# Moving the last expert's weight split behind GpSimd's last slot in an attention and mixture-of-experts kernel

## The chip, the cores and the metric

The kernel runs on the eight cores of one Trainium2 chip. Each core works on one of the eight sequences by itself, and no core talks to another. The metric is the device time in microseconds (us) of the slowest core, for one execution. The engines of a core are PE (matrix products), DVE (VectorE), ACT (ScalarE), POOL (GpSimd) and SP, which here only issues DMAs.

## What is computed

For each sequence `x` of 512 tokens by 128 channels, with six modulation vectors made from a conditioning vector `c`:

```python
h = layernorm(x) * (1 + ca) + sa
x = x + ga * attention(h)                  # 16 heads of 64, softmax over 512 keys
h = layernorm(x) * (1 + cb) + sb           # called u below
# feed-forward: 2 shared experts for every token, 8 routed ones of which the best 2 count
un = rmsnorm(u)
y_e = gelu(un @ W1[e] + b1[e]) @ W2[e] + b2[e]
scores = sigmoid(u @ centroids)
out = x + gb * (u + sum(y_shared) + sum over the top 2 of scores[e] / sum(scores) * y_e)
```

The kernel computes all ten experts for all tokens and multiplies each routed expert's result by a gate that is zero outside the best two.

## The kernel before, in words

**Precision by splitting.** PE gets its float32 operands in a rounded form (`F32R`). To keep the precision, each operand is split in two: a rounded part H and a remainder L = value - H. A product is three passes: H by H, L by H, H by L. So for every expert somebody has to make `w1H`, `w1L`, `w2H`, `w2L` from the raw weights. POOL does this in `split_step`, five instructions for each expert e, all 128 x 512: step 0 multiplies the raw W1 by the norm's gain (L747), step 1 rounds it (L749), step 2 makes the remainder by a subtraction (L751), steps 3 and 4 do the same for W2 (L753, L755). The experts 0 to 6 have buffers of their own (`w_early`), the experts 7, 8 and 9 use the attention's buffers `Q`, `KH` and `KL` (`w_late`), so that the last expert, 9, is split into the tile that the trace calls `t_KL`.

**Slots.** The main part is a hand-written order by slots. Every engine runs `for k in range(LAST)` with `LAST = 97`; in slot k each engine does what belongs to attention tile k (64 tiles: scores, softmax, transposition, products with V), with lags. What comes after the attention of a block of 128 tokens (a "quad"), is the tail: `tail_quad(k, offset)` gives the quad whose tail step is due. The last quad's steps count from slot `LAST_TAIL = 77`: slot 78 POOL makes `rstd2`; slot 81 POOL makes `rr`, `gu` and the new `x` (L777 to L781); slot 82 DVE makes `unq` (L667); slot 83 PE transposes it into `bank_yu` (L377); slot 84 ACT rounds it to `unH`; slot 85 DVE makes the remainder `unL` (L673); slot 86 PE multiplies by the centroids (L385); slot 87 DVE makes `neg_logit` (L678); slot 88 POOL raises e to it (L785, `score`, inside the sigmoid); slots 90 to 93 DVE makes the gates in `dve_route` (L692 to L706), and then counts `gate_ready`.

**Units.** The experts' work is cut in units `(expert, quarter of the hidden size, first token, tokens)`. In `pe_unit(u)` PE does the first product of unit u (L435, into `bank_s`, three passes) and then the second product of unit u - 4 (L460, three passes). Between the two, ACT applies gelu (L559) and rounds (L569, into `KH[:, 1]`, the trace's `t_KH`), and DVE subtracts to get the remainder (L713, into `KL[:, 1]`, the trace's `t_KL`): the second product of unit v waits until DVE has done L713 of unit v (semaphore `g_lo`). Units 0 to 32 stand in the slots by the table `A_AT`; the others follow behind the slots. The units 24 to 47 are the second half of the tokens (256 to 511) of the experts 0 to 5, and each needs the last two quads' `unL`. Expert 9 is in the units 60 to 67, the last ones.

**DVE's L713 and program order.** DVE works strictly in its written order: `dve_slot(k)` does the tail and route steps of slot k first, and then L713 of the unit before each unit of the slot.

**Gates.** Behind the first product of unit 31 PE waits for `gate_ready` of all four quads and transposes the gates (L441). ACT copies them, SP writes them to a DRAM tensor and reads them back spread over 128 partitions, eight DMAs. Then POOL multiplies the eight gate rows by the modulation gain (L1009, "its products with the gate rows") and later adds up the experts' sums (L1014).

**What sets POOL's place for a split.** `SPLIT_PLAN` lists ranges of slots; `SPLIT_SLOTS` is the flat list of 50 slots, and its i-th entry is the slot in which `split_step(pool, i)` is issued, behind the other POOL work of that slot:

```python
            if k in SPLIT_SLOTS:
                split_step(pool, SPLIT_SLOTS.index(k))
```

So expert 8 is split in the slots 68 to 72 and expert 9 in the slots 82, 84, 85, 86 and 87, between L781 (slot 81) and L785 (slot 88). In the slots 89 to 96 POOL has nothing to do.

Of the kernel before, what the change touches and what calls it, by code (L numbers as in the profile page):

```python
# [33 lines left out]
E = E_S + E_R  # L34
# [29 lines left out]
NU, NA = len(UNITS), E_HALVED * HT  # L64
NB = 2 * NA + 6
MOD_AT, MOD_STEP, WARM, KEEP_WARM = 3, 2, 16, 4
SPLIT_PLAN = ((9, 33), (34, 38), (39, 43), (44, 45), (46, 48), (49, 51), (52, 53), (54, 56), (68, 73), (82, 83), (84, 88))
SPLIT_SLOTS = [k for first, last in SPLIT_PLAN for k in range(first, last)]
COPY_BEHIND = (1, 2, 5)
FIRST_V_AT = (1, 2)  # L70
# [20 lines left out]
def chain(eng, sem):  # L91

    seen = [0]

    def link(ins):
        seen[0] += 1
        ins.then_inc(sem, 1)
        eng.wait_ge(sem, seen[0])

    return link  # L100


def program(nc, dram):
    with ExitStack() as ctx:
# [46 lines left out]
        def part(n):  # L151

            return PT[:, n // IT, n % IT, :]
# [4 lines left out]
        def weights(name, e):  # L158
            return w_early[name][:, e, :] if e < EARLY else w_late[e - EARLY][:, W_PARTS.index(name), :]
# [42 lines left out]
        def wait(eng, s, count):  # L202

            if count > 0:
                eng.wait_ge(s, count)
# [20 lines left out]
        def tail_quad(k, offset):  # L226

            if k == LAST_TAIL + offset:
                return QUADS - 1
            q, r = divmod(k - TAIL - offset, KQ)  # L230
            return q if r == 0 and 0 <= q < QUADS - 1 else None
# [506 lines left out]
        def split_step(pool, i):  # L738

            e, step = divmod(i, 5)  # L740
            w1, w2 = raw[:, e % RING_W, 0, :], raw[:, e % RING_W, 1, :]
            if e == EARLY and step == 0:
                pool.wait_ge(s_done, (QUADS - 1) * KQ)
            if step == 0:
                pool.wait_ge(expert_loaded[e % RING_W], 32 * (e // RING_W + 1))
                k = 0 if e < E_S else 1
                split_link(pool.tensor_scalar(w1, w1, g2[:, k:k + 1], 1.0, ALU.mult, ALU.mult))  # L747
            if step == 1:
                split_link(pool.tensor_scalar(weights("w1H", e), w1, 1.0, 0.0, ALU.mult, ALU.add))  # L749
            if step == 2:  # L750
                pool.tensor_tensor(weights("w1L", e), w1, weights("w1H", e), ALU.subtract).then_inc(w_split, 1)  # L751
            if step == 3:
                split_link(pool.tensor_scalar(weights("w2H", e), w2, 1.0, 0.0, ALU.mult, ALU.add))  # L753
            if step == 4:
                pool.tensor_tensor(weights("w2L", e), w2, weights("w2H", e), ALU.subtract).then_inc(w_split, 1)  # L755
# [3 lines left out]
        def split_link(ins):  # L759
            pool_links[0](ins)  # L760

        def pool_slot(pool, k):
            kt = k - 1
            if 0 <= kt < TILES:
                r = kt % RING_P
                pool.wait_ge(rden_done, kt + 1)
                pool.tensor_scalar(prob[:, r, :], prob[:, r, :], rden[:, r:r + 1], 1.0, ALU.mult, ALU.mult  # L767
                                   ).then_inc(p_scaled, 1)
            quad = tail_quad(k, 1)
            if quad is not None:  # L770
                pool.wait_ge(mv2_ready, quad + 1)
                pool_links[0](pool.tensor_scalar(rstd2[:], mv2[:, 1:2], EPS_LN, 1.0, ALU.add, ALU.mult))
                pool.tensor_tensor(rstd2[:], rstd2[:], minus_half[:], ALU.pow).then_inc(rstd2_ready, 1)
            quad = tail_quad(k, 4)
            if quad is not None:
                pool.wait_ge(ms_ready, quad + 1)
                pool_links[0](pool.tensor_scalar(rr[:], ms[:], C * EPS_RMS, 1.0, ALU.add, ALU.mult))  # L777
                pool.tensor_tensor(rr[:], rr[:], minus_half[:], ALU.pow).then_inc(rr_ready, 1)

                pool_links[0](pool.tensor_tensor(gu[:], uq[:], mod[:, 3, :], ALU.mult))  # L780
                pool.tensor_tensor(x[:, quad, :], xq[:], gu[:], ALU.add).then_inc(x_out, 1)  # L781
            quad = tail_quad(k, 11)
            if quad is not None:
                pool.wait_ge(logit_out, quad + 1)
                pool.tensor_tensor(score[:, quad, :], euler[:], neg_logit[:, quad, :], ALU.pow).then_inc(score_exp, 1)  # L785
            if k in SPLIT_SLOTS:
                split_step(pool, SPLIT_SLOTS.index(k))
# [189 lines left out]
        @block.gpsimd  # L977
        def _(pool):
            link = chain(pool, pool_chain)
            pool_links.append(link)  # L980
            link(pool.memset(ident[:], 0.0))
            pool.affine_select(out=ident[:], in_=ident[:], compare_op=ALU.not_equal, fill=1.0, base=0,
                               pattern=[[-1, P]], channel_multiplier=1).then_inc(const_ready, 1)
            link(pool.memset(minus_half[:], -0.5))
            def scaled(q):
                pool.wait_ge(h_ready, q + 1)
                pool.tensor_scalar(hTq[:, q, :], hT[:, q, :], float(DH) ** -0.5, 1.0, ALU.mult, ALU.mult
                                   ).then_inc(hq_ready, 1)

            for q in range(QUADS):  # L990
                if q == 1:
                    scaled(0)
                pool.wait_ge(mv_ready, q + 1)
                link(pool.tensor_scalar(rstd[:, q:q + 1], mv[:, q, 1:2], EPS_LN, 1.0, ALU.add, ALU.mult))
                pool.tensor_tensor(rstd[:, q:q + 1], rstd[:, q:q + 1], minus_half[:], ALU.pow).then_inc(rstd_ready, 1)

            for q in range(1, QUADS):
                scaled(q)
            link(pool.memset(lower[:], 1.0))

            pool.affine_select(out=lower[:], in_=lower[:], compare_op=ALU.is_gt, fill=0.0, base=0,
                               pattern=[[1, E_R], [-1, E_R]], channel_multiplier=0)
            pool.memset(euler[:], EULER)
            for k in range(LAST):
                pool_slot(pool, k)
            for s in range(1, SUMS):
                if s % 4 == 1:
                    pool.wait_ge(gate_loaded[s // 4], 64)
                pool.tensor_scalar(part(s), part(s), modT[:, 2:3], 1.0, ALU.mult, ALU.mult).then_inc(gate_out, 1)  # L1009
            for s in range(1, SUMS - 3):  # L1010

                pool.wait_ge(y_gated, s + 1)
                wait(pool, acc_done, s - 1)
                pool.tensor_tensor(acc, part(0) if s == 1 else acc, part(s), ALU.add).then_inc(acc_done, 1)  # L1014
# [30 lines left out]
```

## Time and profile before

| what | value |
|---|---|
| median of 3 runs | 209.2 us (209.16 to 209.47) |
| the profiled execution, its own time | 208.67 us |
| its span, slowest core (core 0) | 206.9 us |
| spans of the cores | 203.4 to 206.9 us |
| busy: PE, DVE, ACT, POOL | 95%, 74%, 79%, 61% of the span |
| mean granted TensorE clock, core 0 and core 6 | 0.977, 0.990 |

The span runs from the first to the last instruction of the slowest core; the execution's own time is 1.77 us more, for what lies around the span. All rows below are of core 0 unless they name another, and their times count from the start of that core's span.

### The profile page before, as it was taken

Reading aid. Unit: us, or ns where it says so; the run is one execution under the profiler, and the core shown is the slowest. Engines: PE = TensorE matmul, PEld = TensorE weight load, DVE = VectorE, ACT = ScalarE, POOL = GpSimd, SP = SyncE. Lnnn points to the kernel's source line nnn. Section 1 sums busy time; section 2 is a strip of 40 time slices with the busy share of each in tenths; the row PEclk is TensorE's granted clock in tenths of the full one; section 3 lists DMA queues with packets and bytes.
Section 4 is the critical chain, followed back from the end, with each engine's and each line's share of the span. In section 5 each row is a group of like instructions: output and inputs, shape, how many; then the busy total and the mean of one; then the engine's idle time right before and its main releaser. Section 6 shows DMA issues by size and latency. Waiting matters only on the chain.

```text
span 206.9 us, 4443 instructions; the slowest of 8 cores (203.4 to 206.9 us)
## 1 busy us (share of the span) xinstructions
PE 196.5 (95%) x1484; PEld 158.3 (77%) x1484; DVE 153.6 (74%) x390; ACT 164.4 (79%) x398; POOL 126.1 (61%) x177
## 2 busy tenths in 40 slices
PE   6697999999999999999999999999998999999993
PEld 6594667688578678578677778778898999888892
DVE  1269899999777669887788775645898865798472
ACT  2058789899799678899678986974997999888870
POOL 2312454899988867899778995487297000699000
PEclk9889999999999999999999999999999999888999
DMA  4850059235641204613021030000000028400001
GB/s 72 293 176 0 2 129 238 43 87 120 129 118 59 91 14 102 160 44 105 0 76 29 0 101 5 3 0 3 0 0 3 2 35 218 158 0 2 0 3 52
DMA packets 14023, 13.84 MB, mean 67 GB/s; under 512 B 1576, under 2 KB 10920, under 8 KB 14000
## 3 DMA queue, kind: packets, MB, share of 16 engines
q1 hardware_dynamic: 13424, 13.35, 24.6%
q8 instruction: 12, 0.20, 0.4%
q10 hardware_dynamic: 576, 0.20, 0.4%
q14 instruction: 11, 0.09, 0.1%
HBM read 10.12 MB, written 0.28 MB: 50 GB/s over the span
## 4 chain that ended last, share of the span: by engine, by line
PE 78%; DVE 10%; DMA 3%; ACT 3%; issue 2%; POOL 1%; SPq 0%; DVEq 0%; ACTq 0%
PE bank_o L412 13%; PE bank_s L316 13%; PE bank_t L330 12%; PE bank_s L435 11%; PE bank_t L460 6%; PE bank_qkv L272 4%; PE bank_yu L367 4%; DMA t_wk<-wkT_dram 3%; PE bank_qkv L299 3%; PE bank_s L460 2%; DVE t_KL L713 2%; PE bank_qkv L460 2%; PE bank_o L460 2%; DVE t_nmax L602 2%; PE bank_s L285 2%
## 5 line engine op out<-in xcount | busy, mean ns | idle before, releaser
L767 POOL TENSOR_SCALAR t_prob<-t_prob,t_rden 128x512 f32<-128x512 f32 x64 | 45.5, 714 | 23.2 <-DVE t_rden L615 21.6
L602 DVE TENSOR_REDUCE t_nmax<-bank_s 128x1 f32<-128x512 f32 x64 | 43.8, 685 | 10.7 <-PE bank_s L316 9.6
L500 ACT ACTIVATE t_prob<-bank_s,t_nmax 128x512 f32<-128x512 f32 x64 | 44.2, 691 | 5.9 <-DVE t_nmax L602 5.5
L515 ACT ACTIVATE t_PT<-bank_t 128x512 f32<-128x512 f32 x64 | 38.2, 599 | 9.2 <-PE bank_t L330 8.9
L330 PEld LDWEIGHTS bank_t<-t_ident,t_prob 128*128 128x128 f32 x256 | 31.0, 140 | 10.5 <-POOL t_prob L767 1.8
L330 PE MATMUL bank_t<-t_ident,t_prob 128*128 128x128 f32 x256 | 38.6, 274 | 0.0
L713 DVE TENSOR_TENSOR t_KL<-t_prob,t_KH 128x256 fp32r<-128x256 f32 (+1 forms) x54 | 29.6, 565 | 11.7 <-ACT t_KH L569 11.3
L316 PE MATMUL bank_s<-t_KH,t_Q 128*128 128x512 f32 x64 | 31.1, 486 | 1.3 <-DVE t_Q L577 0.9
L559 ACT ACTIVATE t_prob<-bank_s,t_b 128x256 f32<-128x256 f32 (+1 forms) x54 | 26.8, 497 | 5.9 <-PE bank_s L435 5.7
L412 PE MATMUL bank_o<-t_PT,t_V 128*64 128x256 f32 x256 | 31.2, 385 | 0.0
L316 PE MATMUL bank_s<-t_KL,t_Q 128*128 128x512 f32 x64 | 25.3, 396 | 0.0
L412 PEld LDWEIGHTS bank_o<-t_PT,t_V 128*64 128x64 f32 x256 | 17.0, 136 | 9.5 <-issue 2.0
L569 ACT ACTIVATE t_KH<-t_prob 128x256 fp32r<-128x256 f32 (+1 forms) x54 | 23.3, 432 | 0.0
L1009 POOL TENSOR_SCALAR t_PT<-t_PT,t_modT 128x512 f32<-128x512 f32 x8 | 7.1, 906 | 17.3 <-DMA t_PT<-gates 17.3
L316 PEld LDWEIGHTS bank_s<-t_KH,t_Q 128*128 128x128 f32 x64 | 12.3, 192 | 5.9 <-issue 3.1
L435 PE MATMUL bank_s<-t_unH,t_ew1H 128*128 128x256 f32 (+1 forms) x52 | 15.9, 306 | 0.0
L435 PE MATMUL bank_s<-t_unH,t_ew1L 128*128 128x256 f32 (+1 forms) x52 | 15.2, 293 | 0.0
L435 PE MATMUL bank_s<-t_unL,t_ew1H 128*128 128x256 f32 (+1 forms) x52 | 15.0, 289 | 0.0
L615 DVE RECIPROCAL t_rden<-t_den 128x1 f32<-128x1 f32 x64 | 10.0, 156 | 4.7 <-ACT t_prob L500 3.9
L500 ACT ACTIVATION_READ_ACCUMULATOR t_prob<-bank_s,t_nmax 128x1 f32 x64 | 13.0, 204 | 0.0
L316 PEld LDWEIGHTS bank_s<-t_KL,t_Q 128*128 128x128 f32 x64 | 12.2, 191 | 0.3 <-issue 0.2
L435 PEld LDWEIGHTS bank_s<-t_unH,t_ew1H 128*128 128x128 f32 x52 | 10.0, 192 | 0.2 <-ACT t_prob L559 0.2
(231 smaller groups left out, 446.5 us busy)
## 6 DMA issues: line engine op xcount, KB each, us to landing
t_raw<-w1r_dram SPq DMA_DIRECT2D x8, 256.0 KB, 2.8
t_raw<-w2r_dram SPq DMA_DIRECT2D x8, 256.0 KB, 4.2
t_PT<-gates SPq DMA_DIRECT2D x8, 256.0 KB, 6.7
t_KH<-t_KH SPq DMA_DIRECT2D x6, 256.0 KB, 3.1
t_KL<-t_KL SPq DMA_DIRECT2D x6, 256.0 KB, 4.0
t_wk<-wkT_dram SPq DMA_DIRECT2D x2, 256.0 KB, 7.0
t_wq<-wqT_dram SPq DMA_DIRECT2D x1, 512.0 KB, 8.4
t_wv<-wvT_dram SPq DMA_DIRECT2D x1, 512.0 KB, 9.6
```

The lines of the kernel that those rows point to most:

```text
L316: mm = pe.matmul(bank_s[k % RING_S][:], Q[:, par, slot, i * P:(i + 1) * P], part[:, par, slot, :], start=(part is KH), stop=(part is KL))
L330: mm = pe.transpose(bank_t[kt % RING_T][:, a * P:(a + 1) * P], prob[:, kt % RING_P, a * P:(a + 1) * P], ident[:])
L412: mm = pe.matmul(bank_o[HALF[m], cols], V[:, (g // GQ) % 2, g % GQ, a, :], PT[:, g % GQ, a, cols], start=(a == 0), stop=(a == IT - 1), til ...
L435: mm = pe.matmul(h_bank(u)[:, 0:n], weights(w, e)[:, h * P:(h + 1) * P], un[:, t0:t0 + n], start=(n_pass == 0), stop=(n_pass == 2))
L460: mm = pe.matmul(y_bank(s, t0)[:, t0:t0 + n], weights(w, e)[:, h * P:(h + 1) * P], g[:, v % RING_G, 0:n], start=bool(first and n_pass == 0 ...
L500: act.activation(prob[:, r, :], bank_s[k % RING_S][:], ACT.Exp, bias=nmax[:, r:r + 1], accum_out=den[:, r:r + 1]).then_inc(exp_done, 1)
L515: act.activation(PT[:, g % GQ, :, i * P:(i + 1) * P], bank_t[kt % RING_T][:].rearrange("p (a q) -> p a q", a=IT), ACT.Copy).then_inc(t_out, 1)
L559: act.activation(g_buffer(u), h_bank(u)[:, 0:n], ACT.Gelu, bias=b1[:, b:b + 1]).then_inc(g_ready, 1)
L569: act.activation(GH[:, v % RING_G, 0:n], g_buffer(v), ACT.Copy).then_inc(g_hi, 1)
L602: dve.tensor_reduce(nmax[:, r:r + 1], bank_s[k % RING_S][:], AX.X, ALU.max, negate=True).then_inc(max_done, 1)
L713: dve.tensor_tensor(GL[:, v % RING_G, 0:n], g_buffer(v), GH[:, v % RING_G, 0:n], ALU.subtract).then_inc(g_lo, 1)
L767: pool.tensor_scalar(prob[:, r, :], prob[:, r, :], rden[:, r:r + 1], 1.0, ALU.mult, ALU.mult).then_inc(p_scaled, 1)
```

## The change

The last two ranges of slots go out of the table, so that `SPLIT_SLOTS` has 45 entries, and the five steps of expert 9 (i = 45 to 49) are issued in a loop behind the slots:

```diff
-SPLIT_PLAN = ((9, 33), (34, 38), (39, 43), (44, 45), (46, 48), (49, 51), (52, 53), (54, 56), (68, 73), (82, 83), (84, 88))
+SPLIT_PLAN = ((9, 33), (34, 38), (39, 43), (44, 45), (46, 48), (49, 51), (52, 53), (54, 56), (68, 73))
@@ block.gpsimd
             for k in range(LAST):
                 pool_slot(pool, k)
+            for i in range(len(SPLIT_SLOTS), 5 * E):
+                split_step(pool, i)
             for s in range(1, SUMS):
                 if s % 4 == 1:
                     pool.wait_ge(gate_loaded[s // 4], 64)
```

Nothing else changes: PE, DVE, ACT and SP have the same instructions in the same order.

POOL's order at the end of its program, before, from the last quad's `rr` (slot 81) to the products with the gate rows (`t_KL` with `t_raw` is expert 9's split):

```order
L777 TENSOR_SCALAR t_rr<-t_ms 128x1
L778 TENSOR_TENSOR t_rr<-t_rr,t_minus_half 128x1
L780 TENSOR_TENSOR t_gu<-t_uq,t_mod 128x128
L781 TENSOR_TENSOR t_x<-t_xq,t_gu 128x128
L747 TENSOR_SCALAR t_raw<-t_raw,t_g 128x512
L749 TENSOR_SCALAR t_KL<-t_raw 128x512
L751 TENSOR_TENSOR t_KL<-t_raw,t_KL 128x512
L753 TENSOR_SCALAR t_KL<-t_raw 128x512
L755 TENSOR_TENSOR t_KL<-t_raw,t_KL 128x512
L785 TENSOR_TENSOR t_score<-t_euler,t_neg_logit 128x8
L1009 TENSOR_SCALAR t_PT<-t_PT,t_modT 128x512 x8
```

The same place in the changed kernel:

```order
L781 TENSOR_TENSOR t_x<-t_xq,t_gu 128x128
L785 TENSOR_TENSOR t_score<-t_euler,t_neg_logit 128x8
L747 TENSOR_SCALAR t_raw<-t_raw,t_g 128x512
L749 TENSOR_SCALAR t_KL<-t_raw 128x512
L751 TENSOR_TENSOR t_KL<-t_raw,t_KL 128x512
L753 TENSOR_SCALAR t_KL<-t_raw 128x512
L755 TENSOR_TENSOR t_KL<-t_raw,t_KL 128x512
L1011 TENSOR_SCALAR t_PT<-t_PT,t_modT 128x512 x8
```

The split's five instructions have moved behind the `score` instruction L785. L785 itself still waits for DVE's `neg_logit`.

DVE's order from the last quad's `unq` (slot 82) to the gates, the same before and after; L713 of the units 15 to 22 stands ahead of L692, that of the units 23 to 26 among L692 to L700:

```order
L667 TENSOR_SCALAR t_unq<-t_uq,t_rr 128x128
L668 RECIPROCAL t_inv<-t_rr 128x1
L713 TENSOR_TENSOR t_KL<-t_prob,t_KH 128x256 x4
L673 TENSOR_TENSOR t_unL<-bank_yu,t_unH 128x128
L713 TENSOR_TENSOR t_KL<-t_prob,t_KH 128x256 x2
L678 TENSOR_SCALAR t_neg_logit<-bank_yu,t_inv 128x8
L713 TENSOR_TENSOR t_KL<-t_prob,t_KH 128x256 x2
L692 TENSOR_SCALAR t_score<-t_score 128x8
L693 RECIPROCAL t_score<-t_score 128x8
L713 TENSOR_TENSOR t_KL<-t_prob,t_KH 128x256 x2
L695 TENSOR_REDUCE t_total<-t_score 128x1
L696 TENSOR_TENSOR t_higher<-t_score 128x64
```

Nothing moved here; before the change POOL's split runs beside the first half of these rows, since L692 needs `score`, and behind the change the split follows `score` and so runs beside the rows from L692 on.

## Rows read from the trace of the kernel before

**Rows 1.** The page: the chain that ended last, by engine.

```profile
PE 78%; DVE 10%; DMA 3%; ACT 3%; issue 2%; POOL 1%; SPq 0%; DVEq 0%; ACTq 0%
```

**Rows 2.** Timeline of POOL: start us, length us, engine, line, operation [idle before].

```profile
151.85 0.96 POOL L747 TENSOR_SCALAR t_raw<-t_raw,t_g 128x512 f32<-128x512 f32 x1
152.89 0.87 POOL L749 TENSOR_SCALAR t_KL<-t_raw 128x512 fp32r<-128x512 f32 x1
153.84 1.34 POOL L751 TENSOR_TENSOR t_KL<-t_raw,t_KL 128x512 fp32r<-128x512 f32 x1
155.15 0.79 POOL L753 TENSOR_SCALAR t_KL<-t_raw 128x512 fp32r<-128x512 f32 x1
156.02 1.32 POOL L755 TENSOR_TENSOR t_KL<-t_raw,t_KL 128x512 fp32r<-128x512 f32 x1
158.17 1.66 POOL L785 TENSOR_TENSOR t_score<-t_euler,t_neg_logit 128x8 f32<-128x8 f32 x1 [0.83 <-DVE t_neg_logit L678]
175.52 3.04 POOL L1009 TENSOR_SCALAR t_PT<-t_PT,t_modT 128x512 f32<-128x512 f32 x4 [15.69 <-DMA t_PT<-gates]
```

**Rows 3.** Timeline of DVE in the same stretch; "x2" is two instructions back to back.

```profile
153.22 2.24 DVE L713 TENSOR_TENSOR t_KL<-t_prob,t_KH 128x256 fp32r<-128x256 f32 x2
155.38 0.83 DVE L713 TENSOR_TENSOR t_KL<-t_prob,t_KH 128x256 fp32r<-128x256 f32 x1
156.13 0.28 DVE L673 TENSOR_TENSOR t_unL<-bank_yu,t_unH 128x128 fp32r<-128x128 f32 x1
156.33 1.29 DVE L713 TENSOR_TENSOR t_KL<-t_prob,t_KH 128x256 fp32r<-128x256 f32 x1
```

**Rows 4.** Timeline of PE, the same stretch: its two stalls and the row behind.

```profile
155.00 0.28 PE L435 MATMUL bank_s<-t_unH,t_ew1L 128*128 128x256 f32 x1
155.51 0.39 PE L460 MATMUL bank_s<-t_KH,t_ew2H 128*128 128x256 f32 x1 [0.23 <-DVE t_KL L713]
156.46 0.27 PE L385 MATMUL bank_yu<-t_centH,t_unH 128*128 128x8 f32 x1 [0.33 <-DVE t_unL L673]
156.82 0.37 PE L435 MATMUL bank_s<-t_unH,t_ew1H 128*128 128x256 f32 x1
```

**Rows 5.** POOL's split in 22 to 130 us, grouped: busy us, mean ns of one.

```profile
L751 POOL TENSOR_TENSOR t_ew1L<-t_raw,t_ew1H 128x512 fp32r<-128x512 f32 x7 | 9.0, 1280 | 0.0
L749 POOL TENSOR_SCALAR t_ew1H<-t_raw 128x512 fp32r<-128x512 f32 x7 | 4.3, 620 | 0.0
```

**Rows 6.** Engines by stretch: us, busy PE, PEld, DVE, ACT, POOL, PEclk, DMA share, GB/s.

```profile
160.00:164.00 4.00, 4.00 (x36) 3.89 (x35) 3.76 (x17) 3.97 (x13) 0.00 (x0) 1.00 0.01 2
```

**Rows 7.** Timeline of DVE in that stretch.

```profile
161.70 0.76 DVE L713 TENSOR_TENSOR t_KL<-t_prob,t_KH 128x256 fp32r<-128x256 f32 x2
...
163.15 0.23 DVE L706 TENSOR_SCALAR t_gate<-t_rank,t_total 128x8 f32<-128x8 f32 x1
```

**Rows 8.** Timeline of PE there: unit 25's second product, and the gates' transposition.

```profile
162.30 0.28 PE L460 MATMUL bank_t<-t_KH,t_ew2H 128*128 128x256 f32 x1
...
163.70 0.60 PE L441 MATMUL bank_yu<-t_ident,t_gate 128*8 128x128 f32 x4
```

**Rows 9.** Timeline of POOL at the first quad's gates.

```profile
102.39 0.79 POOL L767 TENSOR_SCALAR t_prob<-t_prob,t_rden 128x512 f32<-128x512 f32 x1 [1.12 <-DVE t_rden L615]
```

**Rows 10.** Timeline of DVE at the same place.

```profile
102.40 0.22 DVE L697 TENSOR_TENSOR t_same<-t_score 128x64 f32<-128x64 f32 x1
102.66 0.60 DVE L698 TENSOR_TENSOR t_same<-t_same,t_lower 128x64 f32<-128x64 f32 x1
```

**Rows 11.** Timeline of PE near the start: its longest wait.

```profile
8.37 4.49 PE L285 MATMUL bank_s<-t_hT,t_wk 128*64 128x128 f32 x48 [1.85 <-DMA t_wk<-wkT_dram]
```

**Rows 12.** Engines by stretch, as in rows 6, right behind that wait.

```profile
8.40:11.80 3.40, 3.40 (x32) 3.40 (x34) 1.17 (x3) 0.60 (x1) 0.74 (x2) 0.50 0.94 307
```

**Rows 13.** The same view late in the span, of core 0.

```profile
176.00:190.00 14.00, 14.00 (x61) 11.90 (x61) 12.27 (x17) 12.06 (x22) 11.96 (x12) 0.81 0.15 56
```

**Rows 14.** The same stretch of core 6.

```profile
176.00:190.00 14.00, 14.00 (x62) 11.52 (x61) 11.02 (x15) 12.50 (x22) 11.24 (x9) 0.90 0.00 1
```

## The prediction

> **What bounds the kernel now.** I began with the page's chain that ended last: PE has 78% of it, DVE 10%, POOL 1% [rows 1]. So the end is set by PE's stream of products, and a change of POOL's order can reach the time only through a stall of PE that it takes away or makes. I then read POOL's timeline around expert 9's split [rows 2]: the five instructions run from 151.85 to 157.34 us, then POOL waits 0.83 us for DVE's `neg_logit`, does `score` at 158.17, and has nothing to do until the gate rows land, 15.69 us later. Two things follow. The split does not hold back `score`: it had ended 0.83 us earlier. And the room behind it is wide: the split fits nearly three times in front of L1009, and expert 9 is in the last eight units.
>
> If that were all, the change would cost and bring nothing. What says otherwise is DVE's timeline beside the split [rows 3]. Its L713, which takes 0.38 us each in a back-to-back pair when POOL is idle (0.76 for two [rows 7]), takes 2.24 us for two here, then 0.83, then 1.29. The ends line up: the pair ends at 155.46, 0.28 after POOL's L751 ends at 155.18; the next at 156.21, 0.27 after L753 ends at 155.94; the last at 157.62, 0.28 after L755 ends at 157.34 [rows 2, 3]. So L713 does not run slower, it stands still until POOL's instruction is over and then needs its last 0.28 us. POOL is held up in turn, but less: L749 takes 0.87 where it takes 0.62 elsewhere, L751 1.34 for 1.28 [rows 2, 5]. Not every DVE instruction is stopped: L673, with one input in PSUM, starts at 156.13 in the middle of L755 and takes 0.28 [rows 3].
>
> PE's timeline shows what that costs now [rows 4]. A set of three passes takes 0.35 us. The set that starts its last pass at 155.00 would let L460 follow at 155.12; it starts at 155.51, behind L713's end at 155.46: 0.39 late. L460's set would be over at 155.86 and L385 starts at 156.46 behind L673, which stood in DVE's queue behind a stopped L713: another 0.60 (0.2 of it the restart of the pipeline). So the split's present place costs PE **1.0 us**.
>
> **The change, part by part.** POOL's five instructions move, no DMA with them and no wait: the load of expert 9 is no wait (L747 started now without one [rows 2]), nothing is loaded behind it, and SP's queue is not passed. Their sum alone is 3 x 0.62 + 2 x 1.28 = 4.4 us [rows 5] (L747 and L753 taken as L749, L755 as L751), and 5.5 us with the gaps and beside DVE [rows 2].
>
> *What goes.* Between 152 and 157 DVE has POOL out of its way. L713 is then ready when ACT has rounded, and both waits of PE are gone: L385 at about 155.47, the products behind it at 155.83 instead of 156.82. Term one: **-1.0 us**. A lower bound of the gain is 0, if something hidden is late by as much (ACT, which in the next stretch is busy 3.97 of 4.00 us [rows 6]); an upper one is the same 1.0, since there is no more PE idle time in the stretch.
>
> *What comes.* `neg_logit` no longer stands behind two stopped L713 and comes some 1.4 us earlier, so `score` runs about 156.8 to 158.45, and the split begins there, at 158.5. Without contact it ends at 163.2, with it at about 164. DVE in that stretch is the tightest of the whole tail: of 160 to 164 it is busy 3.76 of 4.00 us, with POOL fully idle [rows 6], since the route steps L692 to L706 are interleaved with one L713 every 0.70 us. All this is now to share with 4.4 us of POOL. I walk through it in the new time, by the two rules that the rows show (a two-input DVE instruction stands until POOL's is over; the one that waited goes first):
> - L747 holds until 159.3; unit 23's L713, started at 158.9, ends at 159.6. L749 holds until 160.1; unit 24's ends at 160.35.
> - L751 gets in at 160.2 and holds until 161.5. L695 passes (one input), L696 stands and ends at 161.6, L697 right behind it.
> - L753 holds until 162.3; L698 stands and ends at 162.4.
> - Now L755 (start 162.38) and unit 25's L713 (start about 162.41) come within 0.03 us of each other. If DVE gets in, unit 25 is done at 162.8, L755 holds until 164.0, unit 26 is done at 164.25. If POOL gets in, it holds until 163.6, unit 25 is done at 163.9, unit 26 at 164.25.
> - L700 to L706 take 0.9 us as before (from 162.47, the end of the pair at 161.70, to 163.38 [rows 7]): gates ready at 165.2 either way.
>
> PE, 1.0 us ahead, wants unit 25's second product at 161.3 (before: 162.30 [rows 8]). It starts at 162.85 or 163.95. In the first case it waits again for unit 26 (wants 163.6, gets 164.3) and 0.2 us for the gates, and L441 starts at 165.2; in the second L441 starts at 165.35. Before it was at 163.70 [rows 8]. So PE leaves the stretch **1.5 to 1.65 us later** than before; stall 2.5 to 2.65, less the 1.0 of term one. I take 1.5. Its bounds: if DVE wins every close race and the small route steps are never stopped, DVE loses only what POOL held in the three long holds less its 0.3 us of slack, and some +0.5 us is left; if L697 is stopped as well, another 0.3 to 0.6 us, +2.1.
>
> One close race has a precedent: POOL's L767 started at 102.39, DVE's L697 at 102.40, and L697 took its usual 0.22 while L767 took 0.79 for 0.69; the L698 behind it, started at 102.66, stood until 103.26 [rows 9, 10]. DVE got in although POOL had started 0.01 us earlier.
> The Trainium skill, SBUF — State Buffer, section "Who interferes with whom", says that the pair of ports is an exclusive lock and that whoever issues first has it for the whole instruction. By that rule L755, 0.03 us ahead, would win over unit 25, the one long stall of 2.65 us would be the case, and the sum +1.65; by the row DVE may win and the sum is +1.5. The same section says that a DVE instruction with at most one SBUF input, outside its two-port modes, does not contend, and L673's row agrees with it.
>
> *Behind the stretch* PE is busy without a gap, and all that hangs on the gates (ACT's copy, the DMAs, L1009, L1014) moves by the same 1.5 us as PE's own stream; POOL's split is over 10 us before the gate rows land. Nothing gives the time back, nothing adds to it. Cost of the later end of the split itself: nothing, covered by the units 32 to 59, which PE still has to do before expert 9.
>
> **Sum.** -1.0 + 2.5 = +1.5 us. The profiled execution (208.67 us, of which 206.9 is span) would become 210.2. It lies 0.5 below the median of the runs, 209.2; on that scale the forecast is 210.7.
>
> **Rivals.**
> 1. *Only the relief is left* (faster). If DVE's waits in the new place are absorbed by the four units that lie between the two products, or if POOL mostly yields, the gain of 1.0 stays: 208.2. For it: POOL loses about 1 us of its 5.5 now too, and four units lie between an L713's gelu and its product. Against it: in the old place, with less DVE work to do, the lock cost 1.0; in the new place DVE has 0.24 us free in 4 [rows 6]. It decides where DVE's delay stays below its slack: unit 25's L713 ends at about 162.1 (the first of the pair at 161.70) and PE takes it at 162.30 [rows 7, 8], so 0.2 us plus those 0.24, against a delay of some 3 us.
> 2. *The stall costs the clock too* (slower still). On core 0 PE waited 1.85 us at 8.37 [rows 11], and for the next 3.4 us its granted clock was 0.50, that is 1.2 GHz instead of 2.4 [rows 12]. A stall of 2.6 us in one piece could do this again, on some of the eight cores, and the slowest counts. Price: 3.4 us at half speed, +1.7: 212.4. Against: there, PE had little to do on either side of the wait, here it comes from a dense stream, and the stall may be in pieces.
> 3. *The pause eases the later clock* (no change). Late in the span the granted clock is 0.81 on core 0 [rows 13], while core 6 has a mean of 0.90 over the same stretch [rows 14]. If the pause made core 0's stretch as core 6's, 14 us x 0.09 = 1.3 us would come back: 209.4. Nothing in the rows ties it to a pause.
> 4. *Milder contact*: races won by DVE, +0.5: 209.7.
>
> **Chances.** Forecast (+1.0 to +2.1) 0.50; rival 2 0.22; rival 1 0.12; rivals 3 and 4 together 0.16, a good half of it within 0.2%. An effect within 0.2%, 0.4 us, is what a measurement of this kernel can't tell from none. So slower 0.77, same 0.10, faster 0.13. The range leaves out rival 1's full gain and the worst of rival 2: 209.1 to 212.5. The forecast's own range is 210.2 to 211.3.
>
> **What would show it.** In the changed kernel: (a) the L713 from 152 to 157 at 0.38 to 0.43 us each, and no PE wait there; (b) `score` about 1.4 us earlier, the split right behind it, lasting 5 to 5.7 us; (c) DVE's L713 and L696 or L698 of that stretch at 0.6 to 1.5 us, ends 0.1 to 0.3 us behind ends of POOL's; (d) PE idle before an L460, 2.5 us in sum between 161 and 166, released by L713; (e) the chain there through DVE; (f) L441 about 1.5 us later. No long DVE instructions in (c) would make it wrong through rival 1; a granted clock below 1 in 162 to 170 would be rival 2.

## The result and the profile after

The changed kernel takes 211.39 us at the median of 8 runs, beside 209.31 for the kernel before on the same chip. In some executions of either kernel two or more cores run at a lower mean clock, here in three of the 8, the profiled one among them (its cores 2 and 3 at 0.86), so the ratio is that of the undisturbed executions (median of the five: 211.0), and all rows below are of the other cores. The ratio is 1.0094, 95% interval 1.0061 to 1.0127, so 2.0 us slower (1.3 to 2.7). The spans of the six undisturbed cores are 207.1 to 209.6 us.

POOL's timeline on core 0; it answers to [rows 2]:

```profile
154.76 1.66 POOL L785 TENSOR_TENSOR t_score<-t_euler,t_neg_logit 128x8 f32<-128x8 f32 x1 [4.92 <-DVE t_neg_logit L678]
156.41 0.69 POOL L747 TENSOR_SCALAR t_raw<-t_raw,t_g 128x512 f32<-128x512 f32 x1
157.19 0.67 POOL L749 TENSOR_SCALAR t_KL<-t_raw 128x512 fp32r<-128x512 f32 x1
157.94 1.34 POOL L751 TENSOR_TENSOR t_KL<-t_raw,t_KL 128x512 fp32r<-128x512 f32 x1
159.25 0.61 POOL L753 TENSOR_SCALAR t_KL<-t_raw 128x512 fp32r<-128x512 f32 x1
159.95 1.26 POOL L755 TENSOR_TENSOR t_KL<-t_raw,t_KL 128x512 fp32r<-128x512 f32 x1
```

DVE's timeline on core 0, the old place of the split first (in two stretches), then the new one; it answers to [rows 3, 7]:

```profile
151.20 0.43 DVE L713 TENSOR_TENSOR t_KL<-t_prob,t_KH 128x256 fp32r<-128x256 f32 x1 [0.28 <-ACT t_KH L569]
151.90 0.43 DVE L713 TENSOR_TENSOR t_KL<-t_prob,t_KH 128x256 fp32r<-128x256 f32 x1 [0.27 <-ACT t_KH L569]
152.60 0.43 DVE L713 TENSOR_TENSOR t_KL<-t_prob,t_KH 128x256 fp32r<-128x256 f32 x1 [0.27 <-ACT t_KH L569]
152.94 0.28 DVE L673 TENSOR_TENSOR t_unL<-bank_yu,t_unH 128x128 fp32r<-128x128 f32 x1
...
156.90 1.24 DVE L713 TENSOR_TENSOR t_KL<-t_prob,t_KH 128x256 fp32r<-128x256 f32 x2
158.05 0.15 DVE L695 TENSOR_REDUCE t_total<-t_score 128x1 f32<-128x8 f32 x1
158.12 1.24 DVE L696 TENSOR_TENSOR t_higher<-t_score 128x64 f32<-128x64 f32 x1
159.28 0.65 DVE L697 TENSOR_TENSOR t_same<-t_score 128x64 f32<-128x64 f32 x1
159.97 1.32 DVE L698 TENSOR_TENSOR t_same<-t_same,t_lower 128x64 f32<-128x64 f32 x1
161.33 0.76 DVE L713 TENSOR_TENSOR t_KL<-t_prob,t_KH 128x256 fp32r<-128x256 f32 x2
```

In the old place no L713 is stopped any more, and each is done 0.43 us after ACT has released it. In the new place three route steps, which take 0.22 us each when nothing stops them (`e2_memset_new` below), take 1.24, 0.65 and 1.32 us, one behind each of POOL's last three instructions; their ends, 159.36, 159.93 and 161.29, lie 0.07 to 0.08 us behind POOL's ends 159.28, 159.86 and 161.21. L695, with one input, passes in 0.15. Not every POOL instruction stops DVE: beside `score` (L785, 154.76 to 156.42) L713 starts at 155.16 and at 155.87 and takes 0.43 both times.

PE's timeline on core 0: unit 0's first product (the reference point of the table below), unit 25's second product, and the gates' transposition. It answers to [rows 8].

```profile
130.62 0.36 PE L435 MATMUL bank_s<-t_unH,t_ew1H 128*128 128x256 f32 x1
...
161.81 0.39 PE L460 MATMUL bank_t<-t_KH,t_ew2H 128*128 128x256 f32 x1 [2.59 <-DVE t_KL L713]
162.03 0.28 PE L460 MATMUL bank_t<-t_KL,t_ew2H 128*128 128x256 f32 x1
...
163.31 0.41 PE L435 MATMUL bank_s<-t_unH,t_ew1H 128*128 128x256 f32 x1
...
163.94 1.05 PE L441 MATMUL bank_yu<-t_ident,t_gate 128*8 128x128 f32 x4
```

PE stands still for 2.59 us in one piece. The six undisturbed cores agree: 2.57 to 2.59. Behind it, from 162.6 us on, the passes start 0.21 us apart on core 0 instead of 0.12. The engines by stretch on core 0 (columns as in [rows 6]) show why, and also the late stretch of [rows 13]:

```profile
162.60:166.00 3.40, 3.40 (x18) 3.09 (x17) 1.88 (x6) 1.59 (x5) 0.00 (x0) 0.50 0.00 0
166.00:170.00 4.00, 4.00 (x34) 3.87 (x33) 1.99 (x5) 3.75 (x11) 0.00 (x0) 1.00 0.02 5
174.00:190.00 16.00, 15.18 (x86) 12.89 (x85) 13.47 (x21) 14.49 (x30) 11.96 (x12) 1.00 0.24 73
```

The granted clock is 0.50, the lower of the two levels (1.2 GHz), for 3.4 us right behind the stall on the cores 0, 1 and 6, and stays 1.00 there on the cores 4, 5 and 7. And the 0.81 late in the span is gone, on all six undisturbed cores.

The chain of waits of core 0 in that stretch, in order of time, answers to [rows 1] for the place in question:

```profile
154.54 0.15 DVE t_neg_logit L678
...
154.76 1.67 POOL t_score L785
...
156.90 1.24 DVE t_KL L713 x2
158.13 0.07 DVE t_total L695
158.20 1.16 DVE t_higher L696
159.36 0.59 DVE t_same L697
...
159.97 1.33 DVE t_same L698
...
161.33 0.44 DVE t_KL L713
...
161.81 0.63 PE bank_t L460 x3
```

Later in the span PE waits once more, ahead of unit 57's first product (it comes before unit 56's second one):

```profile
189.30 0.50 PE L435 MATMUL bank_s<-t_unH,t_KH 128*128 128x512 f32 x1 [0.82 <-DVE t_KL L713]
```

The L713 that it waits for was held up behind another one, which took 1.70 us beside POOL's sum of the experts (L1016), so this is contact with another part of POOL's work (L1014 in the kernel before).

To compare executions whose cores started the middle part up to 4 us apart (they wait for their first weights differently long), I count from a fixed point of the program: the start of unit 0's first product. The table gives when the second product of a unit starts, us from there. For example unit 25 in the kernel before is 162.30 - 132.65 = 29.65, in the changed one 161.81 - 130.62 = 31.19. A letter e with a number is an experiment below.

```
kernel, core          unit 22  unit 24  unit 25  unit 28  unit 36  unit 56
before, 0               27.44    28.95    29.65    32.19    38.04    60.75
changed, 5              26.32    27.72    31.17    33.82    39.70    61.60
changed, 0              26.34    27.74    31.19    35.43    41.28    63.30
e1_memset_old, 0        26.36    27.76    28.46    31.00    36.85    58.83
e2_memset_new, 0        26.37    27.87    28.57    31.11    36.97    58.56
e3_wait_gates, 0        26.32    27.72    28.42    30.96    37.79    59.77
e4_pause_long, 7        27.43    28.94    32.56    36.53    42.39    63.63
e4_pause_long, 0        27.42    28.94    32.58    37.41    43.64    65.17
e5_pause_short, 2       27.45    28.97    31.29    33.91    39.77    61.05
e6_halves_new, 0        26.38    27.78    30.55    33.50    39.36    61.75
e7_paced, 0             26.39    27.79    28.49    31.03    36.95    58.65
e8_halves_old, 0        27.01    28.93    29.64    32.19    38.06    59.31
e9_both_halves, 0       25.86    27.26    27.96    30.50    36.41    58.41
```

Where the time went: by unit 24 the changed kernel is 1.2 us ahead of before; at unit 25 it is 1.5 behind, at unit 28 1.6 behind on core 5 and 3.2 on core 0, whose clock fell. At unit 56 the row "before" is no fair measure, since it holds the stretch of 0.81 [rows 13]; `e8_halves_old`, with the same times at the units 25 to 36 and no such stretch, is at 59.31 there, and beside that the changed kernel is 2.3 us behind on core 5 and 4.0 on core 0. Part of this is the late wait: in the two profiles of the changed kernel 11 of 12 undisturbed cores have one ahead of unit 57 (0.30 to 1.27 us, 0.67 on average over the 12), in those of before, e4, e5 and e8, with the split in the old place, 12 of 32 (0.17 to 1.01 us, 0.20 on average over the 32).

### The profile page after: what moved, and what is told of

It is laid out like the page before. It is cut to its first block, busy times and chain, and to the rows that moved or that the text cites. A ratio compares the mean times of both kernels' runs of the same rounds, so it can differ in the third digit from the quotient of the medians.

```text
span 228.0 us, 4443 instructions; the slowest of 8 cores (207.1 to 228.0 us)
## 1 busy us (share of the span) xinstructions
PE 217.5 (95%) x1484; PEld 172.8 (76%) x1484; DVE 154.0 (68%) x390; ACT 165.4 (73%) x398; POOL 124.9 (55%) x177
## 4 chain that ended last, share of the span: by engine, by line
PE 79%; DMA 9%; DVE 5%; SPq 2%; ACT 2%; POOL 2%; issue 1%
PE bank_o L412 16%; PE bank_s L316 16%; PE bank_t L330 15%; PE bank_s L435 6%; PE bank_qkv L272 6%; DMA t_PT<-gates 4%; PE bank_yu L367 4%; PE bank_t L460 4%; DMA t_wq<-wqT_dram 4%; PE bank_qkv L299 3%; DVE t_KL L713 2%; PE bank_o L460 2%; PE bank_s L460 2%; SPq L833 1%; ACT t_Q L492 1%; POOL t_PT L1011 1%
## 5 line engine op out<-in xcount | busy, mean ns | idle before, releaser
L330 PE MATMUL bank_t<-t_ident,t_prob 128*128 128x128 f32 x256 | 44.8, 306 | 0.0
L330 PEld LDWEIGHTS bank_t<-t_ident,t_prob 128*128 128x128 f32 x256 | 35.5, 155 | 11.6 <-issue 3.7
L713 DVE TENSOR_TENSOR t_KL<-t_prob,t_KH 128x256 fp32r<-128x256 f32 (+1 forms) x54 | 27.2, 515 | 15.8 <-ACT t_KH L569 15.5
L412 PE MATMUL bank_o<-t_PT,t_V 128*64 128x256 f32 x256 | 37.3, 443 | 0.0
L316 PE MATMUL bank_s<-t_KH,t_Q 128*128 128x512 f32 x64 | 34.6, 541 | 0.7 <-DVE t_Q L577 0.7
L412 PEld LDWEIGHTS bank_o<-t_PT,t_V 128*64 128x64 f32 x256 | 19.2, 155 | 12.6 <-issue 2.5
L316 PE MATMUL bank_s<-t_KL,t_Q 128*128 128x512 f32 x64 | 27.8, 434 | 0.0
L316 PEld LDWEIGHTS bank_s<-t_KH,t_Q 128*128 128x128 f32 x64 | 14.1, 220 | 6.3 <-ACT t_prob L500 3.1
L316 PEld LDWEIGHTS bank_s<-t_KL,t_Q 128*128 128x128 f32 x64 | 14.3, 223 | 0.3 <-issue 0.3
L598 DVE COPY t_O<-bank_o 64x256 f32<-64x256 f32 x16 | 6.7, 418 | 7.6 <-PE bank_o L412 7.4
```

Of the source, the lines that this page charges most:

```text
L316: mm = pe.matmul(bank_s[k % RING_S][:], Q[:, par, slot, i * P:(i + 1) * P], part[:, par, slot, :], start=(part is KH), stop=(part is KL))
L330: mm = pe.transpose(bank_t[kt % RING_T][:, a * P:(a + 1) * P], prob[:, kt % RING_P, a * P:(a + 1) * P], ident[:])
L412: mm = pe.matmul(bank_o[HALF[m], cols], V[:, (g // GQ) % 2, g % GQ, a, :], PT[:, g % GQ, a, cols], start=(a == 0), stop=(a == IT - 1), til ...
L713: dve.tensor_tensor(GL[:, v % RING_G, 0:n], g_buffer(v), GH[:, v % RING_G, 0:n], ALU.subtract).then_inc(g_lo, 1)
```

## The experiments

Theory: expert 9's split and DVE's two-input instructions exclude each other, and this alone makes both the relief and the stall; the clock adds on some cores. Rivals: the new place itself costs, through `score`, the gates or POOL's queue, or it is the time that POOL is busy.

**The split without contact.** In `e1_memset_old` and `e2_memset_new` expert 9's split is seven memsets, in the old and in the new place; the split weights of expert 9 are left out.

```diff
@@ def split_step
+            if e == E - 1:
+                if step == 0:
+                    pool.wait_ge(expert_loaded[e % RING_W], 32 * (e // RING_W + 1))
+                n = ("w1H", "w1H", "w1L", "w2H", "w2L")[step]
+                split_link(pool.memset(weights(n, e).bitcast(F32), 0.0))
+                if step in (2, 4):
+                    pool.memset(weights(n, e).bitcast(F32), 0.0).then_inc(w_split, 1)
+                return
```

> The kernel before, but expert 9's five split steps, in their old place, are seven memsets that write and read nothing (expert 9's split weights are left out, all zero). Lock theory: DVE is not stopped any more, L713 at 0.42 us throughout 152 to 157, both PE waits gone, unit 22 to unit 24 comes 1.0 to 1.1 us earlier counted from unit 0's first product. Time then -1.0 us, or less if the later stretch at a granted clock of 0.81 takes some of it back. Rival (POOL's mere order or its time before score matters): L713 stays long or PE's waits stay, and nothing is gained.

> The changed kernel, the same memsets in place of expert 9's split behind the slots (expert 9's split weights are left out). Lock theory: no stall of 2.6 us at unit 25, no half clock on any core, the relief of 1.1 us stays: time as e1, 0.8 to 1.1 us below the kernel before, 2.8 to 3.1 below the changed one. Rival (the later place itself costs, through score, the gates or POOL's queue): stays slower than before by over 1 us.

POOL's and DVE's timelines of `e1_memset_old`, core 0, in the old place:

```profile
148.68 1.71 POOL L745 MEMSET t_KL<- 128x512 f32 x3
...
150.91 1.11 POOL L745 MEMSET t_KL<- 128x512 f32 x2
```

```profile
150.08 0.43 DVE L713 TENSOR_TENSOR t_KL<-t_prob,t_KH 128x256 fp32r<-128x256 f32 x1 [0.27 <-ACT t_KH L569]
150.78 0.43 DVE L713 TENSOR_TENSOR t_KL<-t_prob,t_KH 128x256 fp32r<-128x256 f32 x1 [0.27 <-ACT t_KH L569]
```

DVE's timeline of `e2_memset_new`, core 0, in the new place, where POOL does its memsets from 158.50 to 162.43:

```profile
160.01 0.15 DVE L695 TENSOR_REDUCE t_total<-t_score 128x1 f32<-128x8 f32 x1
160.08 0.22 DVE L696 TENSOR_TENSOR t_higher<-t_score 128x64 f32<-128x64 f32 x1
160.21 0.22 DVE L697 TENSOR_TENSOR t_same<-t_score 128x64 f32<-128x64 f32 x1
160.46 0.23 DVE L698 TENSOR_TENSOR t_same<-t_same,t_lower 128x64 f32<-128x64 f32 x1
```

POOL is busy for 3.7 us in either place, against 4.8 of the real split behind the slots. Beside it L713 keeps its 0.43 and the route steps their 0.22. At unit 25 both kernels are 1.1 to 1.2 us ahead of before, and at unit 36 they still are. The ratios are 0.9967 (0.9919 to 1.0015) and 0.9961 (0.9914 to 1.0007), a gain of 0.7 to 0.8 us that these intervals do not tell from none; the table, which is free of the spread of the start, does. So the place costs nothing up to unit 36; the contact does. In neither has any core the half clock behind 160 us.

**Only L713 beside the split.** `e3_wait_gates` adds `pool.wait_ge(gate_ready, QUADS)` ahead of the loop of the changed kernel.

> The changed kernel, with one wait ahead of the split: POOL waits until DVE has made all gates (gate_ready 4), so that the split runs beside L713 alone. If the cost comes from the route steps L696 to L698 that get stopped one by one ahead of unit 25, the 2.6 us stall is gone; L713 stopped twice by the 1.28 us subtractions leaves PE stalls of 0.5 to 1.2 us in sum: net 0 to -0.6 us against before. If any place beside L713 costs as much, PE stalls 2 us and more and it is slower than before by about 1 us.

PE's timeline of core 0 (160 to 168 us) has one wait:

```profile
165.41 0.39 PE L460 MATMUL bank_t<-t_KH,t_ew2H 128*128 128x256 f32 x1 [0.35 <-DVE t_KL L713]
```

The 2.6 us are gone, and beyond unit 28 PE loses 1.0 us (the step from 30.96 to 37.79 is 6.83, in e1 5.85). Net it is 0.25 us ahead of before at unit 36; the ratio is 1.0007 (0.9958 to 1.0056). So most of the stall hangs on the route steps, which stand in DVE's order ahead of unit 25's L713, and a rest of about 1 us on L713 itself, as in the old place.

**The pause alone.** To see what a stall of PE does to the clock by itself, `e4_pause_long` is the kernel before with unit 25's second product waiting for small instructions on POOL:

```diff
+            for n in range(2):
+                pool_links[0](pool.tensor_tensor(idle8[:], euler[:], neg_logit[:, QUADS - 1, :], ALU.pow))
+            for n in range(2):
+                pool_links[0](pool.tensor_tensor(idle8[:, 0:1], euler[:, 0:1], minus_half[:], ALU.pow))
+            pool.tensor_tensor(idle8[:, 0:1], euler[:, 0:1], minus_half[:], ALU.pow).then_inc(held, 1)
@@ def pe_unit
                 pe.wait_ge(g_lo, v + 1)
+                if v == 25:
+                    pe.wait_ge(held, 1)
```

> The kernel before with its split in the old place, and a pause of PE alone: unit 25's second product waits for a chain of five small pow instructions on POOL, which disturb nobody, until about 165.0 (stall about 2.7 us). It asks what the stall does to the clock by itself. If the pause brings the half clock on some cores (+1.7) and takes away the later 0.81 stretch (-1.7 to -2.8): some cores show 0.5 for 3.4 us near 165, none shows 0.81 later, time +2.5 to +3.2. If the later stretch has nothing to do with the pause, it stays and the time is +2.7 (no half clock) to +4.4.

`e5_pause_short` has the middle loop empty.

> As e4_pause_long with three of the five small instructions, so that the stall ahead of unit 25's second product is about 1.7 us instead of 2.9. If the clock answers to how long PE stands still, the half clock behind the stall is gone on most or all cores and the time is +1.2 to +2.2 against before; if any stall there brings it, the cores show 0.5 for 3.4 us again and the time is +3 or more.

PE's timeline and the engines by stretch of `e4_pause_long`, core 7 and core 0, and of `e5_pause_short`, core 2:

```profile
163.82 0.55 PE L464 MATMUL bank_t<-t_KH,t_ew2H 128*128 128x256 f32 x1 [2.76 <-POOL t_idle L1014]
```

```profile
163.40:166.80 3.40, 2.98 (x14) 2.86 (x15) 0.43 (x1) 0.83 (x3) 0.27 (x1) 0.50 0.00 0
```

```profile
162.40:169.20 6.80, 6.14 (x29) 5.86 (x30) 1.11 (x3) 2.63 (x7) 0.51 (x1) 0.50 0.00 0
```

```profile
162.21 0.36 PE L464 MATMUL bank_t<-t_KH,t_ew2H 128*128 128x256 f32 x1 [1.46 <-POOL t_idle L1014]
```

```profile
160.00:164.00 4.00, 2.54 (x22) 2.30 (x21) 2.22 (x9) 2.33 (x8) 1.99 (x2) 1.00 0.00 0
164.00:168.00 4.00, 4.00 (x35) 3.83 (x32) 2.06 (x6) 3.64 (x11) 0.00 (x0) 1.00 0.02 4
```

A pause of 2.77 us brought the half clock on all eight cores, on two of them for 6.8 us; one of 1.46 on none. The ratios are 1.0298 (1.0209 to 1.0386), which is 6.2 us (4.4 to 8.1) for a pause of under 3, more than I had expected at most, and 1.0084 (1.0033 to 1.0135), 1.8 us (0.7 to 2.8) for one of 1.5. The table agrees with both: beside e8, e4 is 4.3 us (core 7) and 5.9 us (core 0) behind at unit 56, and e5 is 1.7 behind. In neither does any core show the late 0.81; but neither do e1, e2 and the others, which have no pause.

**Shorter holds.** `e6_halves_new` is the changed kernel with each of the two subtractions issued in halves; `e8_halves_old` is the kernel before with the same edit.

```diff
+            if e == E - 1 and step in (2, 4):
+                w, hi, lo = (w1, "w1H", "w1L") if step == 2 else (w2, "w2H", "w2L")
+                for half in range(2):
+                    cols = slice(half * HID // 2, (half + 1) * HID // 2)
+                    ins = pool.tensor_tensor(weights(lo, e)[:, cols], w[:, cols], weights(hi, e)[:, cols], ALU.subtract)
+                ins.then_inc(w_split, 1)
+                return
```

> The changed kernel, with each of expert 9's two subtractions (L751, L755) issued as two instructions of 256 columns, about 0.64 us each instead of 1.28; POOL's work is the same. Theory that a stopped DVE instruction waits for exactly the one POOL instruction that is under way: the three route steps wait for 0.6 us each instead of 1.24, 0.65 and 1.32, more L713 are stopped behind them for 0.6, PE's stall at unit 25 falls from 2.6 to 1.3 to 2.0 us, no core shows the half clock at 162 to 166, time +0.3 to +1.0 against before. Rival (DVE is stopped until POOL's whole queue is through): the stall stays at 2.5 us and more.

> The kernel before, split in its old place, subtractions in halves. Theory: L713 stands for at most 0.65 us each; the PE waits at unit 17 (0.39) and at the centroid product (0.60) shrink, unit 22 comes 0.3 to 0.8 us earlier counted from unit 0; time -0.2 to -0.8. Rival: more, shorter stops add up to the same, nothing is gained.

DVE's timeline of `e6_halves_new`, core 0:

```profile
157.31 0.69 DVE L696 TENSOR_TENSOR t_higher<-t_score 128x64 f32<-128x64 f32 x1
157.93 0.77 DVE L697 TENSOR_TENSOR t_same<-t_score 128x64 f32<-128x64 f32 x1
158.73 0.54 DVE L698 TENSOR_TENSOR t_same<-t_same,t_lower 128x64 f32<-128x64 f32 x1
159.30 1.85 DVE L713 TENSOR_TENSOR t_KL<-t_prob,t_KH 128x256 fp32r<-128x256 f32 x2
```

Each stopped instruction waits for one POOL instruction, now a short one, and the hold comes back on L713 behind them. PE's wait is 1.91 us instead of 2.59, the half clock came on three of eight cores, the ratio is 1.0122 (1.0032 to 1.0212). The stall of 1.9 us is as expected, the clock is not: I had expected it to fall on no core. The time, 2.5 us slower, is above my 0.3 to 1.0, though its interval (0.7 to 4.4) reaches into that. In the old place unit 22 comes 0.43 us earlier, and by unit 24 that is lost. POOL's timeline of `e8_halves_old` and PE's wait there show how:

```profile
155.47 1.67 POOL L746 TENSOR_TENSOR t_KL<-t_raw,t_KL 128x256 fp32r<-128x256 f32 x2
157.09 1.84 POOL L792 TENSOR_TENSOR t_score<-t_euler,t_neg_logit 128x8 f32<-128x8 f32 x1
```

```profile
159.89 0.38 PE L460 MATMUL bank_qkv<-t_KH,t_ew2H 128*128 128x256 f32 x1 [0.25 <-DVE t_KL L713]
```

The split now takes up to 157.1, `score` follows it without a pause, DVE waits for `score` ahead of unit 23's L713, and PE for that. The 0.83 us of room in [rows 2] had been made by the late `neg_logit`. The ratio, 0.9973 (0.9919 to 1.0027), does not tell it from none, and at unit 28 the table shows none: that was my rival, more and shorter stops adding up to the same.

**Pieces at a measured pace.** `e7_paced` is the changed kernel with the wait of e3, the halves of e6, and each of the seven pieces waits for a count of `g_lo` (units whose L713 is done), two more each time:

```diff
+PACE = (28, 30, 32, 34, 36, 38, 40)
@@ def split_step, in the loop over the halves
+                    pool.wait_ge(g_lo, PACE[step + step // 4 + half])
@@ block.gpsimd
+            pool.wait_ge(gate_ready, QUADS)
             for i in range(len(SPLIT_SLOTS), 5 * E):
+                if i % 5 in (0, 1, 3):
+                    pool.wait_ge(g_lo, PACE[i % 5 + (i % 5 == 3)])
                 split_step(pool, i)
```

> A candidate for the best version: the changed kernel, split behind the gates as in e3_wait_gates, subtractions in halves as in e6_halves_new, and each of the seven pieces waits for a g_lo count two units later than the one before (28, 30, ... 40), so that it starts right behind an L713 and DVE has a unit's time to recover. Theory: L713 is late by at most 0.4 us, inside its slack, PE stalls below 0.3 us in sum, the 1.1 us of relief stays whole: -0.8 to -1.1 us against before. Rival: each piece costs PE 0.2 us and more, or the gate products come late for DVE's sums: 0 or slower than before.

> e7_paced unchanged, again, beside e9_both_halves on one chip: -0.7 to -1.1 us against before, faster in more than its interval if the repeats narrow that enough.

`e9_both_halves` also halves expert 8's subtractions, unpaced: the condition above is `e >= E - 2`, and the `PACE` wait stands under `if e == E - 1`.

> e7_paced, and expert 8's two subtractions (slots 68 to 72) in halves too. In the kernel before L751 of expert 8 stops unit 3's L713 for 1.18 us, and PE waits 0.43 us for unL behind it. Theory: that wait shrinks to 0.1 or less, all later units come 0.3 to 0.45 us earlier than in e7_paced, counted from unit 0; time 0.3 to 0.45 us below e7_paced, in sum 1.1 to 1.5 below before. Rival: as with e8_halves_old the gain is lost to another stop a few units later: same as e7_paced.

The engines by stretch of `e9_both_halves`, core 0:

```profile
150.00:158.00 8.00, 8.00 (x70) 8.00 (x70) 5.57 (x18) 7.74 (x24) 1.85 (x2) 1.00 0.01 3
158.00:162.00 4.00, 4.00 (x37) 3.92 (x36) 3.73 (x16) 3.81 (x12) 0.73 (x1) 1.00 0.00 0
162.00:174.00 12.00, 12.00 (x99) 11.71 (x98) 8.73 (x18) 11.70 (x33) 5.49 (x8) 1.00 0.51 137
```

PE stands nowhere in these 24 us. What the halves of expert 8 take away lies earlier: a wait of 0.41 to 0.43 us for `unL`, 7.9 us behind the start of unit 0, is on every undisturbed core of all the other profiles and on none of e9's eight. In e7 PE is 1.16 us ahead of before at unit 28 and 1.09 at unit 36; in e9 1.69 at unit 28. Ratios to before: `e7_paced` 0.9965 (0.9920 to 1.0009), its repeat `e10_paced_again` 0.9946 (0.9921 to 0.9970), `e9_both_halves` 0.9917 (0.9888 to 0.9945), that is 1.7 us faster than the kernel before (1.1 to 2.3). It is the best version here; beside the repeat of e7, on the same chip, it is 0.5 us further ahead at unit 28 and 0.6 in the time, slightly above the 0.3 to 0.45 expected; the intervals of the two ratios overlap, so the 0.6 is not told from none, and the unit times carry it. How much of e7's gain over e3 is due to the halves and how much to the pace was not taken apart.

**The changed kernel again.** `e11_after_again` is the changed kernel as it stands.

> The changed kernel, again. Lock theory with the clock as a second cost: unit 28's second product 1.6 us later than in the kernel before on the cores without a half clock, 3.2 on those with one, counted from unit 0; some but not all cores show 0.5 for 3.4 us at 160 to 166; no core shows 0.81 late in the span; time +1.5 to +2.5. If the half clock of the first profile was an accident of that execution, no core shows it now.

Its runs give no ratio. Its profile has six undisturbed cores: the cores 1 and 4 with the half clock behind the stall, 0, 5, 6 and 7 without; unit 28 at 33.8 on core 0, 35.1 on core 1. No 0.81 late. So the half clock came on 5 of the 12 undisturbed cores of the two profiles.

## Why the prediction was right, and where it missed

The forecast was 210.7 (209.1 to 212.5), +1.5 us; measured 211.39, and by the ratio +2.0 (1.3 to 2.7), an interval that holds the +1.5 too.

- *The relief, -1.0 us.* Right: 1.1 at unit 22 (27.44 to 26.34), in the changed kernel as in e1, where only the contact is taken away. That e1 and e2 agree shows that it is the contact and not the place.
- *The walk through the new place.* Its structure held: L696 stopped by L751, L698 stopped. `score` started 24.14 us behind unit 0's first product (154.76 - 130.62) where before it was 25.52 (158.17 - 132.65), 1.4 earlier, as reckoned; the split lasted 4.8 us (156.41 to 161.21), where I had 5.5 in the branch that I took. One race was called wrongly: L697 did not slip by behind L696 but stood 0.65 us for L753. So L698, not unit 25's L713, stood behind L755. Unit 25, behind L698 in DVE's order, had to wait for the end of the split, and PE stood 2.59 us in one piece: the value of my second branch (2.65), not of the one that I took, in which unit 25 slipped in ahead of L755 and PE waited in three pieces. That its value came out so well is in part luck. In that branch I had the split end 5.1 us behind its start and unit 25 ready 0.3 us behind that; it ended after 4.8, and unit 25 was ready 0.55 behind that (161.76), since L698 came in between. The two misses cancel. Nor did a stopped L697 add the 0.3 to 0.6 us of my upper bound.
- *The precedent [rows 9, 10]* that DVE may win a race of 0.01 us did not repeat. The rule of the Trainium skill, SBUF — State Buffer, section "Who interferes with whom", that whoever issues first has the ports for the whole instruction, says how both races went: L698 started at 159.97, 0.02 us behind L755, and took 1.32 us; L697 started at 159.28, 0.03 behind L753, and took 0.65. The trace of the changed kernel agrees with the rule in both; [rows 9, 10], with a lead of 0.01 us, do not, and for that race the measurement stands. L713's 0.43 beside memsets in e1 agrees with the same section, by which two SBUF inputs contend only with a GpSimd instruction that reads SBUF. One instruction here goes against it: `score` (L785) reads two SBUF inputs for 1.66 us, and L713 beside it keeps its 0.43.
- *Sum without the clock, +1.5 to +1.65.* Right in size: on core 5 unit 25 comes 31.17 - 29.65 = 1.52 us later, unit 28 33.82 - 32.19 = 1.63.
- *Rival 2, the half clock, at 0.22.* I had set it against the forecast, but it is a second cost that adds itself on part of the cores, 1.61 us on core 0 (35.43 - 33.82), as priced (1.7). Neither reason that I gave against it held: the stall was in one piece, and out of a dense stream the clock fell too, on 5 of 12 cores. e4 and e5 show that a pause alone brings it or not. How much of the measured time it makes is less clear, since the slowest core is often one that started late: in the profile it is core 5, without a half clock. In the five undisturbed executions of the changed kernel the slowest core had a mean granted clock of 0.991, 0.984, 0.984, 0.987 and 0.999, so in four of them it had run at a lower clock somewhere.
- *Rival 3, that the pause eases the later clock.* The 0.81 did vanish, but not for a pause: e1, e2, e7 and e9 have none and don't show it. Nor is it usual for the kernel before: in 47 further undisturbed executions 287 of the 376 cores have a mean granted clock of 0.996 or more, which leaves no room for it, where in the first profile the best core had 0.992. By unit 56 it had cost core 0 of that profile 1.4 us (60.75 against 59.31 in e8). So it belonged to that execution. What brought it there stays open.
- *Behind the stretch nothing gives the time back, nothing adds to it.* The second half missed: PE waits there once more, ahead of unit 57, for an L713 held up beside POOL's own work behind the gates. Such a wait also comes with the split in the old place (e5 and e8, 4 of 8 cores each), so it does not need the change; but the changed kernel had it on more cores, 0.67 us on average against 0.20. e2, without the contact at unit 25, has it on 7 of 8 cores. What sets its length was not tested.

So the step that missed is the race at L697 and L698, by which one long stall came instead of three short waits, and with it the half clock on part of the cores. The measured time is 0.5 us above the forecast. The half clock and the late wait can each make as much; these runs do not divide it between them, and the interval does not tell it from none.

## What to carry to other kernels

Before moving an engine's work into its idle time, ask what its instructions lock and what the other holder of the lock does there: POOL's idle stretch was the one in which DVE was 94% busy, with three two-input steps queued ahead of the instruction that PE waits for. Long POOL instructions beside a loaded DVE can be cut into short pieces (here 0.6 to 0.7 us), each released by DVE's own progress counter: in the same later place this, with the halves of expert 8, took 1.7 us off the time of the kernel before (1.1 to 2.3), where moving alone had added 2.0. For expert 9's split, halves without the pace gained nothing in the time, in either place. A stall on PE is to be priced with its clock: 1.5 us cost 1.8 (0.7 to 2.8), 2.8 us cost 6.2 (4.4 to 8.1).

## What the runs showed of the hardware

- TensorE's clock fell behind a pause of PE on more cores the longer the pause was, at the same unit and out of a stream without a gap: 0 of 8 cores for 1.46 us, 3 of 8 for 1.91, 5 of 12 for 2.58, 8 of 8 for 2.77. It then stood at 0.50 for 3.4 us, twice for 6.8.
- DVE's two-input subtraction of 128 x 256 took 0.43 us beside POOL memsets and beside `score` (128 x 8, two SBUF inputs, 1.66 us), and up to 1.51 beside the split's instructions of 128 x 512, which read SBUF; what it takes behind the end of the other is 0.28 us, and 0.08 for the small 128 x 64 steps.
- The same kernel, before, had a stretch of 9 to 15 us at a granted clock of 0.81 on all eight cores in one execution, and 287 of the 376 cores of 47 others have a mean clock that leaves no room for it: a profile's late clock is to be checked against further executions before anything is built on it.
